# Side work of a recurrent stage dealt over its 64 chunks, and a slot-by-slot start of the product behind it

### What is the reference?

```python
def _rmsnorm(x, w):
    return x * jax.lax.rsqrt(jnp.mean(x * x, axis=-1, keepdims=True) + RMS_EPS) * w
# recurrent part, called on xn
x = xn; residual = x; xn = _rmsnorm(x, norm_w)
f = jnp.maximum(jax.nn.sigmoid(xn @ w_forget.T), FORGET_LB)
i = 1.0 - f
v = xn @ w_input.T
o = jax.nn.sigmoid(xn @ w_output.T)
def step(h, inp):                       # per head, over the tokens
    h = ft[..., None] * h + it[..., None] * vt[..., None, :]
    y = ot * h.sum(axis=-1)
s = residual + out
# expert part, called on xn
expert_idx = jnp.argmax(x @ W_router, axis=-1)
h = jax.nn.gelu(jnp.einsum('th,ehi->tei', x, W1) + b1, approximate=False)
y = (the chosen expert's h) @ Wo + bo + x
y = _layer_norm(y, ln_gamma, ln_beta)
# whole
xn = _layernorm(x, axis=-1)
x = x + s * _silu(y)
```

### What does the change do?

In stage one the list of steps is replaced by tables by chunk number: the normed tiles are made in halves, a tile's eight transposed groups are taken two per chunk over four chunks, the eight result groups of the tile before one per chunk (all eight stood behind one chunk), and the sort is cut into nine pieces. ScalarE takes over copying R and V out of PSUM and half of the weight transposes from VectorE. The loads of the two gate matrices are halved, the second input tile is loaded after half of the first matrix and the third and fourth after the other; the stored results go out in halves. The one-hot comparisons of the sort read bf16 in place of f32. The first expert load moves from chunk 36 to 47, and the prefetched 12 gathers from one per chunk at 48 on to two per chunk at 58 on. Behind that, slots come first and the first three chunks second: after each slot's transposes, three chunks are multiplied for it; the second group of expert weights is loaded row by row as the gather buffers that lie there come free. GpSimd's last loop is written anew.

```diff
-ORDER = ["T0", "R0", "C", "F", "W", "T1", "R1", "O", "P0", "T2", "R2", "T3", "R3", "P1", "T4", "R4",
-         "P2", "T5", "R5", "P3", "T6", "R6", "T7", "R7", "P4", "P5", "P6", "P7", "Y7"]
...
-SUMS_AT = {(1, c): (4, c) for c in range(4)}
-SUMS_AT.update({(2, c): (5, c) for c in range(4)})
-SUMS_AT.update({(2, c + 4): (6, c) for c in range(4)})
-SUMS_AT.update({(3, c): (7, c) for c in range(4)})
-ROOT_AT = {(1, 6): 4, (2, 6): 5, (3, 2): 6, (3, 6): 7}
-STAT_AT = {(1, 4): 4, (2, 4): 5, (3, 0): 6, (3, 4): 7}
-XR_AT = {(0, 0): 2, (0, 4): 3, (1, 6): 4, (2, 6): 5, (3, 2): 6, (3, 6): 7}
-XN_AT = {(0, 1): 2, (0, 5): 3, (1, 7): 4, (2, 7): 5, (3, 3): 6, (3, 7): 7}
...
+BEGIN = ["T0", "R0", "C", "F", "W", "V0", "T1", "R1", "O"]
+SUMS_FROM = {2: 3, 3: 9, 4: 16, 5: 22, 6: 28, 7: 34}
+PE_AT = {q: [] for q in range(NT * KC)}
+SUMS_AT, ROOT_AT, STAT_AT, XR_AT, XN_AT = {}, {}, {}, {}, {}
+for _t, _q in SUMS_FROM.items():
+    for _i in range(4):
+        SUMS_AT[_q + _i] = (_t, _i)
+        PE_AT[_q + 7 + _i] += [("T", _t, 2 * _i), ("T", _t, 2 * _i + 1)]
+    STAT_AT[_q + 3], ROOT_AT[_q + 4] = _t, _t
+    XR_AT[_q + 5], XR_AT[_q + 6] = (_t, 0), (_t, 1)
+    XN_AT[_q + 7], XN_AT[_q + 8] = (_t, 0), (_t, 1)
+    PE_AT[_q + 12].append(("R", _t))
+for _t in range(1, NT):
+    PE_AT[8 * _t - 1].append(("V", _t))
+PE_AT[49].append(("S", 1))
+PE_AT[56].append(("S", 2))
+PE_AT[61].append(("S", 3))
+SORT_AT = {47: 1, 50: 2, 51: 3, 52: 4, 53: 5, 54: 6, 57: 7, 58: 8, 62: 9}
...
+            if s == 0 and ch < FC:
+                return FC * j + ch
...
+                sy.wait_ge(d_wf[0], 16)
                 load_x(1)
-                for t in range(NT):
-                    store_xn(t)
-                    if t + 2 < NT:
-                        load_x(t + 2)
-                    if t == 4:
-                        store_y(0)
-                    if t == 5:
-                        store_y(1)
-                    if t == 6:
-                        store_y(2)
-                for t in range(3, NT):
-                    store_y(t)
+                store_xn(0)
+                store_xn(1)
+                sy.wait_ge(d_wo[0], 16)
+                sy.wait_ge(d_wo[1], 16)
+                load_x(2)
+                load_x(3)
+                for q in range(NT * KC):
+                    if q in XN_AT and XN_AT[q][1] == 1:
+                        t = XN_AT[q][0]
+                        store_xn(t)
+                        if t + 2 < NT:
+                            load_x(t + 2)
+                    if q >= KC and q % KC == 4:
+                        store_y(q // KC - 1, 0)
+                    if q > KC and q % KC == 0:
+                        store_y(q // KC - 2, 1)
+                store_y(NT - 2, 1)
+                store_y(NT - 1, 0)
+                store_y(NT - 1, 1)
...
                 for n in range(NT * KC):
                     fmax(n)
-                    if n == 4 * KC + 4:
-                        last = TR["T7"] + 7
+                    if n == 47:
+                        last = TR["T", NT - 1, KC - 1]
                         g.wait_ge(tr_R[last % 2], nth(last, 2))
                         g.wait_ge(d_xn, 16 * NT)
                         load_w1(0)
-                    if n >= 5 * KC + KC and n < 5 * KC + KC + XG:
-                        gather(n - 6 * KC)
+                    if n >= 58:
+                        gather(2 * (n - 58))
+                        gather(2 * (n - 58) + 1)
...
+                load_rows(1, 6)
+                load_rows(1, 7)
+                for k in (3, 4, 5, 0, 1, 2):
+                    b = NBK - XG + (2 * k + XG - (NBK - XG) % XG) % XG + 1
+                    last = TR["G", b, 1]
+                    g.wait_ge(tr_R[last % 2], nth(last, 2))
+                    load_rows(1, k)
...
+                unit(0)
+                unit(1)
                 for n in range(NB):
-                    unit(n)
-                    if n >= 1:
-                        scatter(n - 1)
-                        if n + 2 < NB:
-                            gather_unit(n + 2)
-                scatter(NB - 1)
+                    scatter(n)
+                    if n + 3 < NB:
+                        gather_unit(n + 3)
+                    if n + 2 < NB:
+                        unit(n + 2)
...
+                def do_chunk(q):
+                    t, c = q // KC, q % KC
+                    for which, wT in ((0, wfT), (1, woT)):
+                        g_ = 2 * q + which
+                        if g_ >= 3:
+                            te.wait_ge(pj_F[g_ % 3], g_ // 3)
+                        for k in range(KC):
+                            ins = te.matmul(pj[g_ % 3][:, :], wT[:, k * D + c * 128:k * D + (c + 1) * 128],
+                                            xrT[t % 4][:, k * TT:(k + 1) * TT], start=(k == 0), stop=(k == KC - 1))
+                        ins.then_inc(pj_R[g_ % 3], 1)
+                    if c == 0:
+                        te.wait_ge(vl_F, VL["V", t] + 1)
+                    if q >= 2:
+                        te.wait_ge(vb_F[q % 2], q // 2)
+                    te.matmul(vb[q % 2][:, :], sel_bf[:, c * 128:(c + 1) * 128], vs_bf[t % 2][:, :],
+                              start=True, stop=True).then_inc(vb_R[q % 2], 1)
+                    if t > 0:
+                        do_Y(t - 1, c)
+                    for what in PE_AT[q]:
+                        if what[0] == "T":
+                            do_T(what[1], what[2])
+                        elif what[0] == "R":
+                            do_R(what[1])
+                        elif what[0] == "V":
+                            do_V(what[1])
+                        else:
+                            do_S(what[1])
...
+                for k in range(KC):
+                    do_T(0, k)
+                do_R(0)
+                do_C()
+                do_wT("F", wf_nat, d_wf)
+                do_W()
+                do_V(0)
+                for k in range(KC):
+                    do_T(1, k)
+                do_R(1)
+                do_wT("O", wow_nat, d_wo)
+                emptied_tr(TR["O", 15])
+                for q in range(NT * KC):
+                    do_chunk(q)
+                for i in range(KC):
+                    do_Y(NT - 1, i)
...
+                for h in range(SB):
+                    do_G(0, h)
+                te.wait_ge(d_w1[0], 128)
+                for j in range(NSLOT):
+                    emptied_tr(TR["G", SB * j + SB - 1, 1])
+                    for i in range(max(FC, SB)):
+                        if i < FC:
+                            first(0, i, j)
+                        if i < SB and j + 1 < NSLOT:
+                            do_G(j + 1, i)
+                for c in range(FC, IC):
+                    if c % CH == 0:
+                        te.wait_ge(d_w1[c // CH % 2], 128 * (c // CH // 2 + 1))
+                    for j in range(NSLOT):
+                        first(c // CH, c % CH, j)
...
+                def ev_wT(step, dst):
+                    for i in range(1, 16, 2):
+                        n = TR[step, i]
+                        h, k = i // KC, i % KC
...
+                        sc.activation(dst[:, k * D + h * TT:k * D + (h + 1) * TT], tr[n % 2][:, 0:TT], AF.Identity,
+                                      scale=norw_cm[:, k:k + 1]).then_inc(tr_F[n % 2], 1)
...
+                def ev_V(t):
+                    sc.wait_ge(vl_R, VL["V", t] + 1)
+                    sc.copy(vs_bf[t % 2][:, :], vl[:, :]).then_inc(vl_F, 1)
...
+                def do_chunk(q):
+                    for which, dst in ((0, f_sb), (1, o_sb)):
+                        g_ = 2 * q + which
+                        sc.wait_ge(pj_R[g_ % 3], nth(g_, 3))
+                        if q >= 4 and which == 0:
+                            sc.wait_ge(v_y, q - 3)
+                        sc.activation(dst[q % 4][:, :], pj[g_ % 3][:, :], AF.Sigmoid).then_inc(pj_F[g_ % 3], 1)
+                    if q >= KC:
+                        ev_Y(q // KC - 1, q % KC)
+                    for what in PE_AT[q]:
+                        if what[0] == "T":
+                            ev_T(what[1], what[2])
+                        elif what[0] == "R":
+                            ev_R(what[1])
+                        elif what[0] == "V":
+                            ev_V(what[1])
+                    if q in SUMS_AT:
+                        sums(*SUMS_AT[q])
+                    if q in ROOT_AT:
+                        root(ROOT_AT[q])
...
+                for h in range(SB):
+                    ev_G(0, h)
                 for j in range(NSLOT):
-                    for i in range(1, 2 * SB, 2):
-                        n = TR["G%d" % j] + i
-                        sc.wait_ge(tr_R[n % 2], nth(n, 2))
-                        h, kq = i // 2, i % 2
-                        sc.copy(xT[:, j * KC * SW:(j + 1) * KC * SW].rearrange("p (k n) -> p k n", k=KC)
-                                [:, 4 * kq:4 * kq + 4, h * 128:(h + 1) * 128],
```

(199 more changed lines are left out.)

465 lines of the change are left out of this document (137 added, 328 removed).

### What did one profiled run look like?

How to read it: one execution, slowest core, us unless ns; L and a number is a source line. 1 busy time by engine, 2 the same in 40 slices (tenths; PEclk the granted TensorE clock), 3 DMA queues, 4 the chain that set the end, 5 groups by cost and what they waited for, 6 DMA issues and landing times.

```text
span 1672.6 us, 28253 instructions; the slowest of 8 cores (1648.6 to 1672.6 us)
## 1 busy us (share of the span) xinstructions
PE 1430.6 (86%) x8148; PEld 757.8 (45%) x8148; DVE 545.9 (33%) x897; ACT 635.0 (38%) x1021; POOL 428.8 (26%) x384
## 2 busy tenths in 40 slices
PE   1388877868785799999999999999989999999960
PEld 1234333424333456666666666665434444444420
DVE  2366564666662200000000000000045455555556
ACT  5345485423333444444444444443022222222222
POOL 1010110122322411010110101001146566666663
PEclk9998787789896899999999999999999999999985
DMA  9814204081213686865949497493965466546332
GB/s 210 194 35 117 64 38 143 34 116 37 70 57 95 110 117 126 137 107 108 131 96 154 87 192 107 97 166 101 231 234 174 154 214 214 179 149 214 114 113 76
DMA packets 109000, 213.72 MB, mean 128 GB/s; under 512 B 6200, under 2 KB 71872, under 8 KB 106816
## 3 DMA queue, kind: packets, MB, share of 16 engines
q0 software_dynamic: 59872, 109.60, 34.7%
q1 hardware_dynamic: 48992, 102.31, 19.4%
HBM read 193.02 MB, written 67.11 MB: 156 GB/s over the span
## 4 chain that ended last, share of the span: by engine, by line
PE 53%; DVE 12%; POOL 10%; issue 7%; ACT 5%; DMA 5%; DVEq 5%; another core or an unknown queue 1%; ACTq 1%; POOLq 0%; SPq 0%
PE bank L654 35%; PE bank L571 9%; DMA xu<-x,idx_u 4%; PE bank L668 3%; POOL xnb L434 3%; DVE zv L1155 2%; POOL out L439 2%; ACT junk L725 2%; POOL xnu L425 2%; POOL yu L426 1%; DVE s_sb L873 1%; POOL xu L427 1%; DVE uts L1130 1%; DVE yv L1126 1%
## 5 line engine op out<-in xcount | busy, mean ns | idle before, releaser
L654 PE MATMUL bank<-xT,w 128*128 128x384 bf16 x3584 | 590.3, 328 | 1.2 <-issue 0.4
L654 PEld LDWEIGHTS bank<-xT,w 128*128 x3584 | 352.1, 98 | 235.5 <-issue 7.3
L706 ACT ACTIVATE st<-bank,b1sel 128x384 f32 x448 | 260.9, 582 | 333.5 <-PE bank L654 329.4
L1126 DVE TENSOR_TENSOR yv<-bank,xnb 128x512 f32<-128x512 f32 x64 | 41.2, 686 | 799.9 <-PE bank L668 631.9
L668 PE MATMUL bank<-wo_sb,itB 128*128 128x512 bf16 x1024 | 228.4, 382 | 5.7 <-DMA wo_sb<-wo 5.7
L668 PE MATMUL bank<-wo_sb,itA 128*128 128x512 bf16 x1024 | 225.7, 379 | 2.3 <-issue 1.9
L371 POOL TENSOR_SCALAR f_sb<-f_sb 128x512 f32<-128x512 f32 x64 | 54.0, 843 | 419.5 <-ACT f_sb L759 419.3
L668 PEld LDWEIGHTS bank<-wo_sb,itB 128*128 128x128 bf16 x1024 | 100.6, 98 | 128.7 <-issue 9.5
L668 PEld LDWEIGHTS bank<-wo_sb,itA 128*128 128x128 bf16 x1024 | 100.1, 98 | 123.4 <-issue 3.1
L387 POOL DMA_DIRECT2D w<-w x64 | 47.6, 778 | 404.3 <-PE bank L654 385.7
L808 ACT ACT_TABLE_LOAD x32 | 41.1, 1283 | 262.7 <-DVEq L1136 262.7
(11 more groups left out here) (161 smaller groups left out, 1138.6 us busy)
## 6 DMA issues: line engine op xcount, KB each, us to landing
w<-w POOLq DMA_DIRECT2D x64, 512.0 KB, 24.5
inter<-st SPq DMA_DIRECT2D x32, 1024.0 KB, 14.5
itA<-inter SPq DMA_DIRECT2D x8, 2048.0 KB, 10.3
itB<-inter SPq DMA_DIRECT2D x7, 2048.0 KB
x_a<-x SPq DMA_DIRECT2D x4, 2048.0 KB, 13.7
x_b<-x SPq DMA_DIRECT2D x4, 2048.0 KB, 16.4
xnr<-xn SPq DMA_DIRECT2D x8, 1024.0 KB, 7.8
ysr<-ytm SPq DMA_DIRECT2D x8, 1024.0 KB
```

The costliest lines, as they stand in the source:

```text
L654: ins = te.matmul(bank[W1BANKS[n % NWB]][:, 0:SW], w1k[s % 2][k][:, bass.ds(v, 128)], xT[:, (j * KC + k) * SW:(j * KC + k + 1) * SW], star ...
L706: ins = sc.activation(st[c % NR][:, bass.ds(v, SW)], bank[W1BANKS[n % NWB]][:, 0:SW], AF.Gelu, bias=b1sel[:, j * IC + c:j * IC + c + 1])
L1126: v.tensor_tensor(yv[b][:, half * TT:(half + 1) * TT], bank[2 * (n % 4) + half][:, :], xnb[b][:, half * TT:(half + 1) * TT], OP.add)
```

### What were the times without the change?

| | us |
|---|---|
| median of 3 runs (lowest to highest) | 1672.48 (1671.24 to 1674.07) |
| profiled execution, its own time | 1674.19 |
| its span, slowest core | 1672.6 |
| spans of the eight cores | 1648.6 to 1672.6 |
| TensorE matmul busy | 1430.6 (86% of the span) |
| VectorE busy | 545.9 (33%) |
| ScalarE busy | 635.0 (38%) |
| GpSimd busy | 428.8 (26%) |

### What happened to the run time?

Change in run time: -4.1%.

The changed kernel takes 0.959 of the time before, 95% interval 0.9555 to 0.9625, which is 63 to 74 us less than 1673.28. Its profiled execution, 1597.6 us on the slowest core, is 75 us shorter than the one before. In some executions of either kernel the cores of one die ran at a lower clock and took longer; the ratio leaves them out, so the plain median of four (1620.4, from 1599.37 to 1764.68) is not the figure to use.

The account below looks back on a forecast made before the run. TensorE was taken to set the pace, starved before 595 us, so time saved there comes off the end one for one. 65 + 5 + 20 = 90 us, 1672.5 - 90 = about 1583 us, between 1553 and 1622.

Parts of the forecast that it names:

- TensorE's waits on lumps of side work set stage one, 65 us: Stage one, 145 to 512 us: dealing the side work out removes most of TensorE's waits on it, 65 us saved.
- 103.5 us of waits: Stage one: TensorE's waits on normed tile 34.9, sums of v 33.3, result transposes 19.3 and first weights 16.0 us.
- some clock regained in it: Stage one: part of the 65 us saved comes from TensorE's granted clock, 0.85 before; no separate size given.
- the first product would win 20 us by three chunks slot by slot: First product, 512 to 595 us: two more chunks between the transposes fill TensorE's idle time, 20 us counted.
- fill 28 us of idle time with two more chunks: First product: two more chunks, 36.6 us, fill 28 us idle; 20 counted, allowing for late gathers and weights.
- GpSimd's new last loop issues the same sequence and gains nothing: Last stage: written out, GpSimd's old and new loops issue units, scatters and gathers in the same order; nothing gained.
- the packed sort would bind VectorE: Stage one: the sort, packed into 16 chunks, will bind VectorE there; no separate size given.
- The way to slower that was named: Stage one: ScalarE's added work and late sort end make 64 chunks 0.7 us longer each, about 1693 us; slower 0.03.
- 65 + 5 + 20 = 90 us: Whole kernel: 65 us saved in stage one, 5 in the opening, 20 in the first product, none in the last stage.

### Why was the prediction right in time, and which terms were wrong?

**The main cause.** The change saves 74 us in stage one (421.1 to 347.1, medians over the cores), and little elsewhere. Of these 74 us 42.9 are idle time of TensorE and 30.8 are busy time of the same 1851 matmuls, as the granted clock rose from 0.85 to 0.94. With the dealing of copies, transposes, normed tiles and sort undone in one, that stage took 45.4 us longer, the busy time rose again by 24.5 us and the idle time by 20.0, and the clock fell to 0.89. So the dealing is shown to be worth 45 of the 74 us: most of the shorter busy time and not quite half of the shorter idle time.

**The forecast that TensorE's waits on lumps of side work set stage one, 65 us: right in its cause, its size partly luck.** The 65 us were to come out of 103.5 us of waits. These were read over the first 600 us, and two of their rows lie largely or wholly in the opening, ahead of the first gate matmul at 94.92 us. TensorE's waits before, first from 0 to 94.92 us, then from there to 518.5:

```profile
PE bank L479 <- DVEq L839: 26.3, 1, 26.3
PE bank L503 <- DVE wfT L859: 16.0, 7, 14.1
```

```profile
PE bank L578 <- DVE vs_bf L864: 33.3, 4, 17.1
PE bank L529 <- ACT ytm L749: 19.3, 24, 4.9
PE bank L479 <- DVEq L839: 8.6, 2, 4.8
```

So 61.2 of the 103.5 us stand in stage one, and 65 could not be saved out of them. Idle time fell by 42.9 us; that the stage came out near the forecast is due to the 31 us of clock, which had no size in it. The mechanism is best seen where VectorE sorts. TensorE's rows of the kernel before, around 360 us:

```profile
359.89 1.89 PE L571 MATMUL bank<-xrT,woT 128*128 128x512 bf16 x8
378.91 0.58 PE L578 MATMUL bank<-vs_bf,sel_bf 128*128 128x512 bf16 x1 [17.14 <-DVE vs_bf L864]
```

It waits 17.14 us for a copy of 0.68 us, because VectorE is in 18 us of sort and runs its instructions in order. Moving only that copy to ScalarE in the kernel before saved 18.8 us in stage one; the wait for the copies fell from 33.3 to 5.2 us and 13.6 us returned at the next dependence on VectorE. Here the wait row overstated what its removal was worth: the engine behind it was as late for the next thing.

**The clock was named and not sized.** The forecast said "with some clock regained in it"; the shorter busy time that goes with it is 31 of the stage's 74 us. The kernel before shows a lump of result transposes and the gate matmuls behind it:

```profile
282.50 1.07 PE L529 MATMUL bank<-ident_bf,yfm 128*128 128x128 bf16 x8 [4.87 <-ACT ytm L749]
...
286.17 2.86 PE L571 MATMUL bank<-xrT,wfT 128*128 128x512 bf16 x8
288.87 1.89 PE L571 MATMUL bank<-xrT,woT 128*128 128x512 bf16 x8
```

Behind the 4.87 us wait the granted clock is 0.50 up to 286.17 us, the lower of the two levels (1.2 GHz); it is 0.66 over the next eight gate matmuls, which take 2.86 us, and 1.00 (2.4 GHz) over the eight behind them, which take 1.89. That TensorE's clock is held down by default and released by activity is what the Trainium skill says in "TensorE: Matmul & The Clock Gate", Part 1; these rows agree.

**The forecast that the first product would win 20 us by three chunks slot by slot: wrong, it lost 7.8** (640.2 to 648.0). The step that failed is to fill 28 us of idle time with two more chunks and to take off 8 for late gathers and weights. The idle time was not filled. TensorE from the first transposed block to the last slot's matmuls, before with one chunk (core 7) and after with three (core 5):

```profile
518.50:597.70 79.20, 57.63 (x448) 36.23 (x448) 17.83 (x42) 32.30 (x56) 30.55 (x33) 0.82 0.50 101
438.20:538.10 99.90, 79.31 (x673) 54.10 (x674) 17.82 (x42) 45.54 (x84) 34.41 (x38) 0.96 0.61 105
```

It idles 20.6 us after and 21.6 before (medians over the cores 20.2 and 18.6), since each slot's first chunk now waits for the slot's own last transposes to be copied, 18.7 us in all. Still the stretch grew by only 26.3 us (73.9 to 100.2, medians) for two chunks that take 36.6 at full pace, with a higher clock: about 10 us are won. But ending three chunks at once then makes TensorE wait 10.5 to 20.4 us (median 15.5): all three row buffers are full, their stores all start together, and on core 5 the fourth chunk's first activation waits 26.48 us for one. That is more than was won. With a fourth buffer that wait was gone and the first product was still 650.5 us, since TensorE then waited, 21.7 us on core 5, for the second group of expert weights. That group can only be loaded into the gather buffers as they come free, and the queues are full with it and the stores (DMA share 0.90 to 1.09 from 520 to 580 us). Two limits stood one right behind the other; removing the nearer gained nothing. With two chunks in place of three the kernel took as long, 0.96 of the time before.

**The forecast that GpSimd's new last loop issues the same sequence and gains nothing: right.** The last stage takes 506.8 us after and 506.6 before, medians over the cores.

**The forecast that the packed sort would bind VectorE: it fits the rows.** The changed kernel's stage one, cut where the sort begins:

```profile
91.35:340.00 248.65, 224.66 (x1417) 113.30 (x1418) 172.25 (x277) 173.70 (x311) 38.35 (x54) 0.97 0.30 84
340.00:438.20 98.20, 72.38 (x436) 37.14 (x434) 76.74 (x147) 31.87 (x57) 35.69 (x31) 0.86 0.57 112
```

Up to 340 us TensorE (second figure) is busy for 224.66 of 248.65 us at a clock of 0.97; behind it for 72.38 of 98.20 at 0.86, while VectorE (fourth) has 76.74 us of work. So 25.8 of the stage's 49.8 us of idle time stand beside the sort, and 18.2 of these are waits for VectorE. With the sort back in lumps the stage was only 1.5 us longer, as it would be if the sum of VectorE's work there bound it, however it was cut.

**The way to slower that was named did not come.** ScalarE, with more to do, was to make each chunk 0.7 us longer. Its busy time in stage one rose from 188.08 to 205.57 us on the profiled cores while the stage fell by 76.8.

**The terms.** Forecast 65 + 5 + 20 = 90 us; measured, as medians over the cores, 74.0 + 3.0 - 7.8, with nothing in the last stage: 69 us, beside 63 to 74 by the interval. The time held because the stated range was wide, 50 to 119 us of gain; the 28 us that the first product fell short were in part made up by 9 us more in stage one.

**What stays open.** Some 29 of the 74 us of stage one survive with the dealing undone, 23 of them idle time. What is left there are the places by chunk number, which also keep the sort's lump away from the tile's copy of v, and the opening and the order of loads; none of these was tried alone. The wait for the copies of v, 33.3 us in the kernel before and 12.8 there, makes it likely that the 18.8 us of the copy moved alone are most of the 29; no run showed it.

### What carries over to other kernels?

When one engine in program order feeds the one that sets the pace, cut its side work to the size of a chunk and move small copies that others wait for off the busy engine; measure the parts together, since here undoing three of them one by one cost 21 us and with two more, all at once, 45. Count the clock beside the idle time: the same matmuls at 0.85 and 0.94 differed by 31 us. Read a sum of waits over the stretch that it is to explain: 42 of 103.5 us lay outside it here. Before filling idle time by starting later work early, write down what the earlier work will then wait for, which buffers all come full at once and which loads can only start then; the gain lies behind the last of these limits, not the first.

### What did the runs show of the hardware?

The sort's one-hot comparisons read bf16 in place of f32 and did not get faster. VectorE's rows of the tile, before and after:

```profile
L1021 DVE TENSOR_TENSOR oh_lo<-iota_f,sm x2: 4426/4426/4426, 363.9 to 410.7; 128x4096 bf16<-128x4096 f32 x2
```

```profile
L1050 DVE TENSOR_TENSOR oh_lo<-iota_bf,dig_bf x2: 4425/4426/4426, 371.6 to 395.5; 128x4096 bf16<-128x4096 bf16 x2
```

Both take 4426 ns for 4096 elements. One operand is broadcast along the innermost dimension. The Trainium skill, "VectorE: DVE Perf Modes", section "Mode 2×_1P", asks for 16-bit data with a step of one element for two results a cycle; the broadcast operand has none, and the unchanged 4426 ns agrees. No run here tried the comparison with both operands contiguous.
